# Four engine lists rearranged: each engine runs the same pieces in another order per step

## Chip, cores and metric

The kernel runs on one Trainium2 chip, one program on each of its 8 cores, with no exchange between them. The metric is the device time of one launch, in microseconds (us), of the slowest core.

## What is computed

The input x is (4, 1024, 128). First one causal attention over the sequence (one head of 128), added to x and normalised. Then six layers, each of this form, and a last normalisation:

```python
x = attn_layer(shift_tokens(x), Wqkv[i], q_scale[i], k_scale[i], Wo[i]) + x   # 16 heads of 64
x = ffn_layer(shift_tokens(x), ln_g[i], ln_b[i], W1[i], b1[i], W2[i], b2[i]) + x
...
q, k = l2norm(q) * qs, l2norm(k) * ksc          # then rotary, with a scale per position
sim  = q @ k over the own and the previous window of 32 tokens, * 8, masked, softmax, @ v
ffn  = (a * gelu(gate)) @ W2, with (a, gate) = layernorm(x) @ W1
```

`shift_tokens` takes half of the features from the token before. Everything is fp32; the large products are made of three products of rounded high and low parts.

## The kernel before

Each core computes 640 tokens of one sequence, as 5 tiles of 128 tokens per layer, 30 tiles T = 0 to 29 in all (T modulo 5 is the tile's place in its layer). The attention half of a layer goes tile by tile. The feed-forward half goes in chunks f = 0 to 17, three per layer, of 2, 2 and 1 tiles; a layer's chunks are worked on beside tiles with T modulo 5 = 4, 1 and 3 (the last two are tiles of the next layer). Tiles with T modulo 5 = 0 or 2 have no chunk beside them.

There are no loops on the chip. For each engine, Python walks a list of pieces once per step s and writes out the instructions of each piece; `at_tile(s - 7, add_k)` writes the piece for tile s - 7 if there is such a tile, `at_chunk` does so for the chunk that is due at that step, `at_weights` for a weight piece of a layer. An engine runs its instructions in exactly this order and waits at semaphores; a step number means nothing to another engine. So a constant added to all offsets of one list changes nothing, and the list may be read as a ring: what counts is which piece comes before which, and by how many tiles the pieces on one engine lag one another.

The pieces that matter below, by engine (the line is that of the profile):

- **TensorE (PE)**: `mean` (L688), `variance` (L694) and `spread` (L701) are the three products of a chunk's layernorm; `project_k`, `project_q` (L619 to L621) the projections; `turn_p`, `turn_k`, `turn_q`, `turn_o` (all L598) transposes of the probabilities, of k, q and of the attention output, in halves 0 and 1; `weigh` (L671) probabilities times v, `scores` (L659), `outputs` (L680), `up` and `down` the feed-forward products. Transposes and values share two PSUM banks in turn, so each waits until the one before the last was copied out.
- **VectorE (DVE)**: `sum_q` (L1073), `scale_k` (L1086, k times its norm, both operands in SBUF), `add_eps` (L1145, reads what `variance` made), `diagonal` (L1151, identity times the reciprocal deviation, both in SBUF; `spread` waits for it), `normed` (L1159), `low_part` (L1164; `up` waits for it), `rotate_k0`, `rotate_k1`, `rotate_q0`, `rotate_q1` (L1036, L1040), `inverse` (L1116), `floor_q` (L1081), `floor_k` (L1077), `share` (L1122; `scores` of half 0 wait for it), `bias` (L1100), `fetch` (L1016, L1017), `next_rot` (L345), and at the end of the program `last_sum` (L1188 to L1196) and `last_normed` (L1204).
- **GpSimd (POOL)**: `deviation` (L496, a power of -0.5 on 128x2, between `add_eps` and `diagonal`), `norm_k` and `norm_q` (L472, L477, the same on 128x16), `add_k` and `add_q` (L481, L485, sums of 128x1024 after the rotations), `split_weights` (L339, low part of one weight piece: K, Q, W1 or V, each once per layer for the next layer).
- **ScalarE (ACT)**: `exps` (L894), copies out of PSUM, `square_k`, `gain` (L905, L906, after `normed`), `gates` (L913), `round_weights` (L332, ahead of the split of the same piece).
- The queue of SP issues the moves of v into `vbd` and the loads of weight pieces; its order is not in these lists, but each load of a weight piece waits for a split.

The chain of a chunk's layernorm on which the prediction turns is: `variance` (PE), `add_eps` (DVE), `deviation` (POOL), `diagonal` (DVE), `spread` (PE), `normed` (DVE), `gain` (ACT), `low_part` (DVE), `up` (PE).

Of the kernel before, what the change touches and what calls it, by code (L numbers as in the profile page):

```python
# [33 lines left out]
ALL = LAYERS * TILES  # L34
# [22 lines left out]
def build(nc, t):  # L57
    ctx = ExitStack()
    with ctx:
# [131 lines left out]
        K_PIECE, Q_PIECE, W1_PIECE, V_PIECE = range(4)  # L191
        PIECES = 4
        PIECE_STEP = {K_PIECE: -4, Q_PIECE: -3, W1_PIECE: -2, V_PIECE: 0}

        STEPS = range(-3, ALL + 20)

        def tile_at(s, behind):
            return s - behind if 0 <= s - behind < ALL else None
# [179 lines left out]
        with nc.Block() as block:  # L378
# [50 lines left out]
            def _(pool):  # L429
# [72 lines left out]
                        nc.gpsimd.tensor_tensor(rs1[:, tile:tile + n], ve1[:, tile:tile + n], half[:, 0:n], ALU.pow).then_inc(f_rs, 1)  # L502

                for s in STEPS:
                    at_weights(s - 7, split_weights, V_PIECE)
                    at_chunk(s - 15, last_deviation)
                    at_weights(s - 8, split_weights, K_PIECE)
                    at_tile(s - 7, add_k)
                    at_weights(s - 8, split_weights, W1_PIECE)
                    at_tile(s - 7, add_q)  # L510
                    at_tile(s - 7, norm_k)
                    at_chunk(s - 6, squares)
                    at_chunk(s - 6, deviation)
                    at_weights(s - 8, split_weights, Q_PIECE)
                    if s == -3:
                        rest_of_first()
                    at_tile(s - 7, norm_q)

            @block.tensor
            def _(pe):  # L520
# [217 lines left out]
                        mm.then_inc(f_turned, 1)  # L738

                for s in STEPS:  # L740
                    at_chunk(s, mean)
                    at_tile(s - 1, turn_q, 0)
                    at_tile(s, project_k)
# [9 lines left out]
                    at_tile(s - 2, weigh)  # L753
                    at_tile(s - 1, turn_q, 1)
                    at_chunk(s, up, 0)
                    at_chunk(s, up, 1)
                    at_tile(s - 1, scores, 0)
                    if s == -3:
                        rest_of_first()
                    at_tile(s - 2, turn_o, 0)  # L760
                    at_tile(s - 2, turn_o, 1)
                    at_tile(s - 1, scores, 1)
                    at_chunk(s, up, 2)
                    at_tile(s - 2, outputs)
                    at_tile(s, values, 0)
                    at_chunk(s, down)
                    at_tile(s, values, 1)

            @block.scalar
            def _(act):  # L770
# [144 lines left out]

                fetch(0)
                for s in STEPS:
                    at_tile(s, copy_k, 0)
                    at_weights(s, round_weights, W1_PIECE)
                    at_tile(s - 2, next_wo)  # L920
                    at_tile(s + 1, square_q)
                    at_weights(s + 1, round_weights, Q_PIECE)
                    at_tile(s, copy_k, 1)
                    at_tile(s, copy_q, 1)
                    at_tile(s + 2, fetch_one_of, 1)
                    at_tile(s + 2, fetch_one_of, 3)
                    at_chunk(s + 1, gates, 0)
                    at_tile(s - 1, copy_o, 0)
                    at_tile(s - 1, copy_o, 1)
                    at_tile(s + 1, carry_k)  # L930
                    at_weights(s + 2, round_weights, K_PIECE)
                    at_chunk(s + 1, gates, 1)
                    at_chunk(s + 1, gates, 2)
                    at_tile(s, exps, 0)
                    if s == -3:
                        rest_of_first()
                    at_tile(s + 2, fetch_one_of, 4)
                    at_tile(s + 1, copy_v, 0)
                    at_tile(s + 2, fetch_one_of, 0)
                    at_tile(s + 2, fetch_one_of, 2)  # L940
                    at_tile(s, exps, 1)
                    at_chunk(s + 1, next_ff)
                    at_tile(s + 1, copy_q, 0)
                    at_tile(s, copy_p, 0)
                    at_tile(s, copy_p, 1)
                    at_tile(s + 2, square_k)
                    at_weights(s + 2, round_weights, V_PIECE)
                    at_chunk(s + 2, gain)

            @block.vector  # L950
            def _(dve):
# [252 lines left out]
                            nc.vector.tensor_scalar(x, x, ag1[:, i, 0:1], rs1[:, i:i + 1], ALU.subtract, ALU.mult).then_inc(f_out, 1)  # L1204

                for s in STEPS:
                    at_tile(s - 9, fetch_one_of, 2)
                    at_chunk(s - 16, last_normed)
                    at_tile(s - 9, fetch_one_of, 0)
# [16 lines left out]
                    at_tile(s - 10, top, 0)  # L1226
                    at_tile(s - 9, rotate_q1)
                    at_tile(s - 10, bias, 0)
                    at_chunk(s - 13, last_sum)
                    at_chunk(s - 9, hidden, 0)  # L1230
                    at_tile(s - 9, sum_k)
                    at_tile(s - 10, top, 1)
                    at_chunk(s - 9, hidden, 1)
                    at_chunk(s - 9, hidden, 2)
                    at_tile(s - 9, next_rot)
                    at_tile(s - 9, floor_k)
                    at_tile(s - 11, add_x)
                    at_chunk(s - 8, shift)
                    at_chunk(s - 9, add_y)
                    at_tile(s - 10, bias, 1)  # L1240
                    at_tile(s - 8, fetch_one_of, 1)
                    at_tile(s - 8, fetch_one_of, 3)
                    at_tile(s - 9, copy_v, 1)
                    at_tile(s - 8, fetch_one_of, 4)


def first_token(half):
# [89 lines left out]
```

## Time and profile before

| what | value |
|---|---|
| time, 3 runs | median 674.26 us (673.37 to 735.35) |
| the profiled execution | 672.7 us, slowest core 6 with a span of 670.8 us |
| spans of the 8 cores | 664.9 to 670.8 us |
| mean granted TensorE clock | 0.957 to 0.969 |
| busy, core 6 | PE 578.9, DVE 526.8, ACT 519.4, POOL 422.9 us |

The span runs from the first to the last instruction of a core; 1.9 us of the execution lie outside the slowest span. The first attention takes some 45 us, then a layer repeats almost unchanged every 98.5 to 99 us. Busy shares are means over stretches with different limits; the rows below are therefore taken from single steps.

### The profile page before, as it was taken

To read this page: it belongs to the slowest core of one execution; us is meant where nothing else is said; L and a number is where in the kernel's file an instruction comes from. 1 tells how busy PE (TensorE), PEld (TensorE's weight loads), DVE (VectorE), ACT (ScalarE), POOL (GpSimd) and SP (SyncE) were. 2 spreads that over 40 slices of the span, in tenths; PEclk is the share of its full clock that TensorE was granted. 3 is DMA by queue.
4 is the path that set the end of the run, shared out by engine and by line. 5 is a ranking of instruction groups with operands and counts; after the bars stand their busy time and mean duration, and the time that the engine had idled before them with its cause. 6 is when DMAs were issued, how large, how long until landed. Compare 5 with 4: busy or idle time off the path is not lost.

```text
span 670.8 us, 18098 instructions; the slowest of 8 cores (664.9 to 670.8 us)
## 1 busy us (share of the span) xinstructions
PE 578.9 (86%) x6615; PEld 466.1 (69%) x6615; DVE 526.8 (79%) x932; ACT 519.4 (77%) x1115; POOL 422.9 (63%) x204
## 2 busy tenths in 40 slices
PE   5956798999897989998989998899998899999774
PEld 2745576777786777776777777677777677777563
DVE  0858788887888888887888887887988897988434
ACT  3524877888887989887989897888896989798641
POOL 7527767586667676776675866675767674666101
PEclk9977898999999999998999998999998999999885
DMA  8222422343422442423342423342413222321200
GB/s 224 80 79 56 123 61 57 91 108 85 116 65 67 108 108 68 116 61 89 93 111 69 117 51 96 97 108 71 116 49 93 67 58 52 89 61 42 64 1 21
DMA packets 34593, 55.11 MB, mean 82 GB/s; under 512 B 9806, under 2 KB 14156, under 8 KB 34508
## 3 DMA queue, kind: packets, MB, share of 16 engines
q1 hardware_dynamic: 31258, 50.45, 29.6%
q10 hardware_dynamic: 3250, 3.52, 1.9%
q8 instruction: 55, 0.90, 0.6%
q14 instruction: 30, 0.25, 0.1%
HBM read 22.14 MB, written 0.33 MB: 34 GB/s over the span
## 4 chain that ended last, share of the span: by engine, by line
PE 43%; DVE 19%; issue 13%; POOL 13%; ACT 10%; DMA 1%; SPq 0%; ACTq 0%; DVEq 0%; POOLq 0%
PE ps L598 9%; PE ps L671 7%; POOL rn L472 6%; PE ps L659 6%; ACT prob L894 4%; POOL rstd L496 4%; DVE t L1040 3%; PE ps L619 3%; DVE mx L1092 3%; DVE ss L1068 3%; PE ps L621 3%; PE ps L620 3%; DVE sqc L1151 3%; DVE on L1122 2%; PE ps L714 2%
## 5 line engine op out<-in xcount | busy, mean ns | idle before, releaser
L894 ACT ACTIVATE prob<-ps,nb,rn 128x64 f32<-128x64 f32 x480 | 148.6, 419 | 6.5 <-DVE nb L1100 5.8
L477 POOL TENSOR_TENSOR rn<-ss,half 128x16 f32<-128x16 f32 x30 | 87.1, 2904 | 88.1 <-DVE ss L1081 88.1
L485 POOL TENSOR_TENSOR t<-t 128x1024 f32<-128x1024 f32 x30 | 71.0, 2366 | 47.7 <-DVE t L1040 47.7
L472 POOL TENSOR_TENSOR rn<-ss,half 128x16 f32<-128x16 f32 x30 | 87.3, 2908 | 17.5 <-DVE ss L1077 16.0
L1036 DVE TENSOR_TENSOR t<-ps,rot 128x1024 f32<-128x1024 f32 x60 | 73.1, 1219 | 26.5 <-ACT sq L845 17.8
L598 PE MATMUL ps<-ident,t 128*128 128x128 f32 x480 | 75.6, 293 | 20.3 <-ACT vsb L874 9.6
L598 PEld LDWEIGHTS ps<-ident,t 128*128 128x128 f32 x480 | 56.3, 149 | 39.2 <-issue 29.0
L481 POOL TENSOR_TENSOR t<-t 128x1024 f32<-128x1024 f32 x30 | 71.4, 2380 | 12.3 <-DVE t L1040 12.0
L1040 DVE TENSOR_TENSOR t<-ps,rot 128x512 f32<-128x512 f32 x120 | 76.7, 680 | 0.0
L868 ACT COPY kpad<-ps 64x512 f32<-64x512 f32 x120 | 69.1, 576 | 3.2 <-PE ps L598 1.7
L659 PE MATMUL ps<-kpad,qT 128*32 128x128 f32 x1920 | 64.9, 276 | 0.0
L671 PE MATMUL ps<-vbd,pT 128*32 128x128 f32 x1920 | 61.3, 282 | 0.7 <-DVE ysh L1159 0.7
L671 PEld LDWEIGHTS ps<-vbd,pT 128*32 128x32 f32 x1920 | 53.0, 113 | 12.1 <-issue 10.8
L619 PE MATMUL ps<-wqk_lo,xs_hi 128*128 128x512 f32 x120 | 56.6, 471 | 4.9 <-DVE xs_lo L1017 4.9
L680 PE MATMUL ps<-oT,wo 128*128 128x128 f32 x480 | 60.1, 278 | 0.7 <-ACT oT L828 0.7
L659 PEld LDWEIGHTS ps<-kpad,qT 128*32 128x32 f32 x1920 | 48.8, 109 | 16.3 <-issue 16.3
L680 PEld LDWEIGHTS ps<-oT,wo 128*128 128x128 f32 x480 | 56.0, 192 | 3.5 <-issue 3.5
L1092 DVE TENSOR_REDUCE mx<-ps 128x8 f32<-128x512 f32 x60 | 41.1, 685 | 20.4 <-PE ps L659 20.4
L828 ACT COPY pT<-ps 128x512 f32<-128x512 f32 x60 | 32.3, 589 | 27.3 <-PE ps L598 27.3
L621 PE MATMUL ps<-wqk_hi,xs_hi 128*128 128x512 f32 x120 | 48.9, 407 | 0.0
L620 PE MATMUL ps<-wqk_hi,xs_lo 128*128 128x512 f32 x120 | 48.8, 407 | 0.0
L828 ACT COPY oT<-ps 128x512 f32<-128x512 f32 x60 | 32.2, 590 | 15.3 <-PE ps L598 14.5
(130 smaller groups left out, 1391.3 us busy)
## 6 DMA issues: line engine op xcount, KB each, us to landing
vbd<-vsb SPq DMA_DIRECT2D x480, 64.0 KB, 2.0
raw<-in_wqkv SPq DMA_DIRECT2D x18, 512.0 KB, 4.1
rot<-in_rot SPq DMA_DIRECT2D x6, 640.0 KB, 4.9
wo<-in_wo ACTq DMA_DIRECT2D x5, 512.0 KB, 4.4
raw<-in_w SPq DMA_DIRECT2D x6, 341.0 KB, 3.3
qk_sc<-in_qk_sc SPq DMA_DIRECT2D x6, 128.0 KB, 5.1
w<-in_w ACTq DMA_DIRECT2D x5, 128.0 KB
t<-in_xT SPq DMA_DIRECT2D x1, 512.0 KB, 3.4
```

The lines of the kernel that those rows point to most:

```text
L472: nc.gpsimd.tensor_tensor(rn[:, T % 2, 1, :], ss[:, T % 2, 1, :], half[:, :], ALU.pow).then_inc(k_norm, 1)
L477: nc.gpsimd.tensor_tensor(rn[:, T % 2, 0, :], ss[:, T % 2, 0, :], half[:, :], ALU.pow).then_inc(q_norm, 1)
L481: nc.gpsimd.tensor_tensor(t1[:, 1, :], t1[:, 1, :], t2[:, 1, :], ALU.add).then_inc(k_added, 1)
L485: nc.gpsimd.tensor_tensor(t1[:, 0, :], t1[:, 0, :], t2[:, 0, :], ALU.add).then_inc(q_added, 1)
L598: mm = nc.tensor.transpose(ps[:, bank, m * P:(m + 1) * P], src[:, o:o + P], ident[:, :])
L619: nc.tensor.matmul(ps[:, bank, :], xs_hi[:, T % 2, :], lo, start=True, stop=False)
L659: mm = nc.tensor.matmul(ps[w * WIN:(w + 1) * WIN, 4 + j, (m % 4) * P:(m % 4 + 1) * P], qT[:, T % 2, m, w * WIN:(w + 1) * WIN], kpad[:, m, ...
L671: mm = nc.tensor.matmul(ps[w * WIN:(w + 1) * WIN, 4 + m // 4, (m % 4) * P:(m % 4 + 1) * P], pT[:, m, w * WIN:(w + 1) * WIN], vbd[:, T % 2, ...
L680: mm = nc.tensor.matmul(ps[:, 1, 0:P], wo[:, m, :], oT[:, m, :], start=(m == 0), stop=(m == PAIRS - 1))
L894: e = nc.scalar.activation(prob[:, n * DH:(n + 1) * DH], banks(4, 2)[:, n * DH:(n + 1) * DH], ACT.Exp, bias=nb[:, T % 2, n:n + 1], scale=r ...
L1036: nc.vector.tensor_tensor(by_head(t1[:, g, :]), src, cos, ALU.mult).then_inc(done, 1)
L1040: nc.vector.tensor_tensor(by_head(t2[:, g, :])[:, :, e:e + DH // 2], src[:, :, DH // 2 - e:DH - e], sin, ALU.mult).then_inc(done, 1)
```

## The change

No operation, wait, buffer or load is changed. The lists of POOL, PE, ACT and DVE are written in another order, with other offsets, and the range of steps is longer (a step in which no piece is due writes nothing). With the constant offsets taken out, this is what differs in order:

- POOL: the split of Q stood behind `deviation` and ahead of `norm_q`; it now stands between `add_k` and `add_q`. The split of W1 stood between `add_k` and `add_q` and now stands behind `add_q`. K and V keep their places. `norm_q` now follows `deviation` directly. `last_deviation` comes 4 steps sooner in its list.
- PE: both `turn_p` come ahead of `project_q` of half 0; `spread` comes behind `turn_k` of half 0 and no longer ahead of it; `last_turn` is a little later. All else keeps its order.
- DVE: `scale_k` comes ahead of `add_eps`; `floor_q` comes ahead of `diagonal`; `low_part` comes behind `rotate_k1`, then `inverse`, then `share`; `hidden` of part 1 and `top` of half 1 come ahead of `sum_k`; `floor_k` behind `add_x`; the `fetch` for tiles with T modulo 5 = 2 ahead of `copy_v`; `next_rot` 3 steps sooner; the three `last_sum` and `last_normed` stand behind all other work.
- ACT: `gain` comes behind `copy_k` of half 0; `gates` of part 1 ahead of both `copy_o`; `fetch` for T modulo 5 = 1 and 3 ahead of `square_q`; the rounding of K and of Q one step later, that of W1 behind `gates` of part 1.

```diff
-                STEPS = range(-3, ALL + 20)
+                STEPS = range(-3, ALL + 86)
 # POOL
-                    at_weights(s - 7, split_weights, V_PIECE)
-                    at_chunk(s - 15, last_deviation)
-                    at_weights(s - 8, split_weights, K_PIECE)
-                    at_tile(s - 7, add_k)
-                    at_weights(s - 8, split_weights, W1_PIECE)
-                    at_tile(s - 7, add_q)
-                    at_tile(s - 7, norm_k)
-                    at_chunk(s - 6, squares)
-                    at_chunk(s - 6, deviation)
-                    at_weights(s - 8, split_weights, Q_PIECE)
-                    at_tile(s - 7, norm_q)
+                    at_chunk(s - 54, squares)
+                    at_chunk(s - 54, deviation)
+                    at_tile(s - 55, norm_q)
+                    at_weights(s - 54, split_weights, V_PIECE)
+                    at_weights(s - 55, split_weights, K_PIECE)
+                    at_chunk(s - 58, last_deviation)
+                    at_tile(s - 54, add_k)
+                    at_weights(s - 55, split_weights, Q_PIECE)
+                    at_tile(s - 54, add_q)
+                    at_weights(s - 55, split_weights, W1_PIECE)
+                    at_tile(s - 54, norm_k)
 # PE, from variance to weigh
-                    at_chunk(s, variance)
-                    at_tile(s, project_q, 0)
-                    at_tile(s - 2, turn_p, 0)
-                    at_chunk(s - 4, last_turn)
-                    at_tile(s - 2, turn_p, 1)
-                    at_chunk(s, spread)
-                    at_tile(s - 1, turn_k, 0)
-                    at_tile(s - 1, turn_k, 1)
-                    at_tile(s, project_q, 1)
+                    at_chunk(s - 33, variance)
+                    at_tile(s - 35, turn_p, 0)
+                    at_tile(s - 35, turn_p, 1)
+                    at_tile(s - 33, project_q, 0)
+                    at_chunk(s - 37, last_turn)
+                    at_tile(s - 34, turn_k, 0)
+                    at_chunk(s - 33, spread)
+                    at_tile(s - 34, turn_k, 1)
+                    at_tile(s - 33, project_q, 1)
...
 # DVE, from centre to rotate_q0
-                    at_chunk(s - 9, centre)
-                    at_tile(s - 10, sum_q)
-                    at_chunk(s - 9, add_eps)
-                    at_tile(s - 10, scale_k)
-                    at_chunk(s - 9, diagonal)
-                    at_tile(s - 11, total)
-                    at_chunk(s - 9, normed)
-                    at_tile(s - 11, inverse)
-                    at_tile(s - 10, floor_q)
-                    at_tile(s - 9, rotate_k0)
-                    at_chunk(s - 9, low_part)
-                    at_tile(s - 9, rotate_k1)
-                    at_tile(s - 11, share)
-                    at_tile(s - 9, rotate_q0)
+                    at_chunk(s - 43, centre)
+                    at_tile(s - 44, sum_q)
+                    at_tile(s - 44, scale_k)
+                    at_chunk(s - 43, add_eps)
+                    at_tile(s - 44, floor_q)
+                    at_chunk(s - 43, diagonal)
+                    at_tile(s - 45, total)
+                    at_chunk(s - 43, normed)
+                    at_tile(s - 43, rotate_k0)
+                    at_tile(s - 43, rotate_k1)
+                    at_chunk(s - 43, low_part)
+                    at_tile(s - 45, inverse)
+                    at_tile(s - 45, share)
+                    at_tile(s - 43, rotate_q0)
...
 # DVE, ahead of that
+                    at_tile(s - 41, next_rot)
+                    at_chunk(s - 73, last_sum)
+                    at_chunk(s - 82, last_normed)
 # ACT, around gain and the rounding
+                    at_tile(s - 13, square_k)
+                    at_weights(s - 13, round_weights, V_PIECE)
+                    at_tile(s - 14, copy_k, 0)
+                    at_tile(s - 16, next_wo)
+                    at_chunk(s - 13, gain)
...
+                    at_tile(s - 14, copy_k, 1)
+                    at_weights(s - 14, round_weights, Q_PIECE)
+                    at_tile(s - 14, copy_q, 1)
+                    at_chunk(s - 13, gates, 0)
+                    at_chunk(s - 13, gates, 1)
+                    at_weights(s - 14, round_weights, W1_PIECE)
+                    at_tile(s - 15, copy_o, 0)
+                    at_weights(s - 13, round_weights, K_PIECE)
+                    at_tile(s - 15, copy_o, 1)
```

## Rows read from the trace of the kernel before

**Rows 1.** Stretches from a chunk's variance to the next turn_q, core 6; columns as headed.

```profile
core 6: us, PE busy (x) PEld busy (x) DVE busy (x) ACT busy (x) POOL busy (x), PEclk, DMA share, GB/s
106.78:130.19 23.41, 20.12 (x220) 16.87 (x218) 18.16 (x29) 16.39 (x31) 14.72 (x7) 0.85 0.35 92
206.91:227.63 20.72, 17.37 (x219) 14.45 (x218) 18.00 (x28) 16.46 (x32) 14.79 (x7) 1.00 0.40 104
304.41:326.49 22.08, 18.72 (x220) 15.90 (x218) 18.10 (x28) 17.11 (x33) 14.78 (x7) 0.92 0.37 98
403.22:425.34 22.12, 18.76 (x219) 15.96 (x218) 18.17 (x28) 16.58 (x32) 14.80 (x7) 0.92 0.38 97
502.14:524.31 22.17, 18.82 (x219) 16.00 (x218) 18.19 (x28) 17.10 (x33) 14.78 (x7) 0.92 0.29 74
601.02:619.60 18.58, 17.36 (x220) 14.46 (x218) 14.49 (x27) 15.82 (x32) 12.20 (x5) 1.00 0.24 58
```

**Rows 2.** Waits of PE: total us, times, longest.

```profile
PE ps L701 <- DVE sqc L1151: 21.7, 17, 2.9
```

**Rows 3.** Timeline of DVE, 300 to 317 us: start, length, idle before.

```profile
302.80 1.21 DVE L1073 TENSOR_REDUCE ss<-sq 128x16 f32<-128x1024 f32 x1
304.95 0.16 DVE L1145 TENSOR_SCALAR var<-ps 128x2 f32<-128x2 f32 x1 [0.94 <-PE ps L694]
305.03 1.23 DVE L1086 TENSOR_TENSOR t<-t,rn 128x1024 f32<-128x1024 f32 x1
306.85 2.56 DVE L1151 TENSOR_TENSOR sqc<-ident,rstd 128x256 f32<-128x256 f32 x1 [0.59 <-POOL rstd L496]
...
311.06 0.25 DVE L1116 RECIPROCAL rden<-den 128x16 f32<-128x16 f32 x1
```

**Rows 4.** Timeline of POOL, 282 to 330 us.

```profile
296.25 2.36 POOL L485 TENSOR_TENSOR t<-t 128x1024 f32<-128x1024 f32 x1 [2.35 <-DVE t L1040]
...
305.19 1.62 POOL L496 TENSOR_TENSOR rstd<-var,half 128x2 f32<-128x2 f32 x1 [1.62 <-DVE var L1145]
306.79 2.34 POOL L339 TENSOR_TENSOR wqk_lo<-raw,wqk_hi 128x1024 fp32r<-128x1024 f32 x1
311.41 2.90 POOL L477 TENSOR_TENSOR rn<-ss,half 128x16 f32<-128x16 f32 x1 [2.29 <-DVE ss L1081]
```

**Rows 5.** Timeline of all engines, 600.9 to 606 us, last layer.

```profile
600.50 1.02 ACT L894 ACTIVATE prob<-ps,nb,rn 128x64 f32<-128x64 f32 x3
...
601.02 0.50 PE L694 MATMUL ps<-mean_c,sqc 128*128 128x1 f32 x4
...
602.16 1.04 PE L598 MATMUL ps<-ident,prob 128*128 128x128 f32 x8
...
603.46 0.43 DVE L1151 TENSOR_TENSOR sqc<-ident,rstd 128x256 f32<-128x256 f32 x1 [0.59 <-POOL rstd L496]
...
603.94 0.71 PE L701 MATMUL ps<-sqc,ones 128*128 128x128 f32 x4 [0.73 <-DVE sqc L1151]
...
604.48 1.04 PE L598 MATMUL ps<-ident,t 128*128 128x128 f32 x8
```

**Rows 6.** Timeline, 636 to 642 us, behind the last tile's scale_k.

```profile
638.69 0.70 POOL L496 TENSOR_TENSOR rstd<-var,half 128x2 f32<-128x2 f32 x1 [0.94 <-DVE var L1145]
```

**Rows 7.** Timeline of PE, 246 to 257 us, T modulo 5 = 1.

```profile
249.92 0.71 PE L701 MATMUL ps<-sqc,ones 128*128 128x128 f32 x4 [0.74 <-DVE sqc L1151]
```

**Rows 8.** Timeline, 282 to 297 us, T modulo 5 = 3.

```profile
287.11 0.49 PE L701 MATMUL ps<-sqc,ones 128*128 128x128 f32 x2 [0.46 <-DVE sqc L1151]
```

**Rows 9.** Timeline, 663 to 672 us, the end of the program.

```profile
664.98 0.49 DVE L1188 TENSOR_TENSOR xnat<-ps,xnat 128x128 f32<-128x128 f32 x2
...
666.18 0.60 DVE L1204 TENSOR_SCALAR xnat<-xnat,ag,rs 128x128 f32<-128x128 f32 x2
```

**Rows 10.** Timeline, 84 to 89 us: DVE under a power of POOL.

```profile
86.56 2.91 POOL L472 TENSOR_TENSOR rn<-ss,half 128x16 f32<-128x16 f32 x1
...
86.60 0.20 DVE L1100 SCALAR_TENSOR_TENSOR nb<-mx,rn 128x8 f32<-128x8 f32 x1
86.73 0.27 DVE L1016 TENSOR_TENSOR xs_lo<-xT,xs_hi 64x128 fp32r<-64x128 f32 x1
```

More of the change, by code:

```diff
@@ L752, in _ @@
-                    at_tile(s, project_q, 1)
[L753 to L757, printed above, removed]
+                    at_tile(s - 34, values, 0)
+                    at_chunk(s - 34, down)
+                    at_tile(s - 34, values, 1)
+                    at_chunk(s - 33, mean)
+                    at_tile(s - 34, turn_q, 0)
+                    at_tile(s - 33, project_k)
@@ new lines, in _ @@
+                    at_chunk(s - 33, variance)
[7 more added lines that the diff above has]
+                    at_tile(s - 33, project_q, 1)
+                    at_tile(s - 35, weigh)
+                    at_tile(s - 34, turn_q, 1)
@@ L758, in _ @@
+                    at_chunk(s - 33, up, 0)
+                    at_chunk(s - 33, up, 1)
+                    at_tile(s - 34, scores, 0)
+                    at_tile(s - 35, turn_o, 0)
+                    at_tile(s - 35, turn_o, 1)
+                    at_tile(s - 34, scores, 1)
+                    at_chunk(s - 33, up, 2)
+                    at_tile(s - 35, outputs)
                     if s == -3:
                         rest_of_first()
-                    at_tile(s - 2, turn_o, 0)
-                    at_tile(s - 2, turn_o, 1)
@@ L762, in _ @@
[L762 to L767, printed above, removed]
             @block.scalar
@@ L917, in _ @@
                 for s in STEPS:
[L918 to L934, printed above, removed]
+                    at_tile(s - 15, copy_p, 1)
+                    at_tile(s - 13, square_k)
+                    at_weights(s - 13, round_weights, V_PIECE)
+                    at_tile(s - 14, copy_k, 0)
@@ L938, in _ @@
[L938 to L948, printed above, removed]
+                    at_chunk(s - 13, gates, 0)
@@ new lines, in _ @@
+                    at_chunk(s - 13, gates, 1)
[3 more added lines that the diff above has]
+                    at_tile(s - 15, copy_o, 1)
+                    at_tile(s - 13, carry_k)
+                    at_chunk(s - 13, gates, 2)
+                    at_tile(s - 14, exps, 0)
+                    at_tile(s - 12, fetch_one_of, 4)
+                    at_tile(s - 13, copy_v, 0)
@@ L950, in _ @@
+                    at_tile(s - 12, fetch_one_of, 2)
+                    at_tile(s - 12, fetch_one_of, 0)
+                    at_tile(s - 14, exps, 1)
+                    at_tile(s - 13, copy_q, 0)
+                    at_tile(s - 14, copy_p, 0)
+                    at_chunk(s - 13, next_ff)
             @block.vector
@@ L1206, in _ @@
                 for s in STEPS:
-                    at_tile(s - 9, fetch_one_of, 2)
-                    at_chunk(s - 16, last_normed)
-                    at_tile(s - 9, fetch_one_of, 0)
-                    at_chunk(s - 9, centre)
-                    at_tile(s - 10, sum_q)
-                    at_chunk(s - 9, add_eps)
+                    at_tile(s - 45, top, 0)
+                    at_tile(s - 44, rotate_q1)
+                    at_tile(s - 45, bias, 0)
+                    at_chunk(s - 44, hidden, 0)
@@ L1213, in _ @@
+                    at_chunk(s - 73, last_sum)
+                    at_chunk(s - 44, hidden, 1)
+                    at_tile(s - 45, top, 1)
+                    at_tile(s - 44, sum_k)
+                    at_chunk(s - 44, hidden, 2)
+                    at_tile(s - 41, next_rot)
+                    at_tile(s - 46, add_x)
+                    at_tile(s - 44, floor_k)
                     if s == -3:
                         rest_of_first()
-                    at_tile(s - 10, scale_k)
-                    at_chunk(s - 9, diagonal)
@@ L1228, in _ @@
[L1228 to L1244, printed above, removed]
+                    at_chunk(s - 43, shift)
+                    at_chunk(s - 44, add_y)
+                    at_chunk(s - 82, last_normed)
+                    at_tile(s - 45, bias, 1)
+                    at_tile(s - 43, fetch_one_of, 1)
@@ new lines, in _ @@
+                    at_tile(s - 43, fetch_one_of, 3)
+                    at_tile(s - 43, fetch_one_of, 2)
+                    at_tile(s - 44, copy_v, 1)
+                    at_tile(s - 43, fetch_one_of, 0)
+                    at_tile(s - 43, fetch_one_of, 4)
+                    at_chunk(s - 43, centre)
[4 more added lines that the diff above has]
+                    at_chunk(s - 43, diagonal)
```

9 lines of the change are left out of this document (3 added, 6 removed).

## The prediction

> **What bounds the kernel now.** I read the windows first, then the waits of PE, then the timelines of DVE and POOL around the longest wait. In the six windows [rows 1], one per layer, all from the variance product of a layer's first chunk to the next turn_q, PE is busy for 17.4 to 20.1 us of 18.6 to 23.4 us: PE is the bound, and only what makes it wait or slows its clock counts. The six windows hold the same PE instructions (218 to 220), but the last layer needs 18.58 us and the five others 20.72 to 23.41 us. The list of waits names the reason: the longest in total is spread waiting for diagonal, 21.7 us in 17 times [rows 2].
>
> In the slow windows the timelines show why. diagonal takes 2.56 us [rows 3], against 0.43 us in the last layer [rows 5]. It starts 0.06 us behind the split of Q on POOL (306.79, for 2.34 us) [rows 4] and ends 0.28 us behind that split's end. Both read two operands of SBUF, and the later one stood still until the earlier was through. The last layer has no next layer's Q to split. In four of the five windows the wait also costs clock: after an idle time of up to 2.9 us [rows 2] the granted clock, a mean over the levels of 2.4 and 1.2 GHz, is 0.85 or 0.92 there, and 1.00 (2.4 GHz throughout) in the window of 20.72 us and in that of the last layer [rows 1]. So the excess over 18.58 us is 2.14 us of pure wait in the second window and 3.50 to 4.83 us where the clock fell after it.
>
> **The change part by part.**
>
> *The split of Q leaves that place.* It goes behind add_k and ahead of add_q, earlier in the same round of the list than diagonal. Its gain is the sum of the excesses over the last layer's window [rows 1]: 4.83 + 2.14 + 3.50 + 3.54 + 3.59 = 17.6 us. Its cost in the new place: POOL idles there, 2.35 us ahead of add_q [rows 4], and the split takes 2.34 us, so add_q starts within 0.1 us of where it did. Beside it DVE runs rotations, which read one operand from PSUM and are not held. Without that cover it would delay add_q by up to 2.3 us in 5 steps. The ring is safe behind it too: the load of the V piece waits for the split and stands ahead of a move of v on SP's queue, and now both come sooner. W1's split behind add_q falls into the idle time ahead of norm_k in its step: 0. K and V keep their neighbours: 0.
>
> *scale_k ahead of add_eps.* Before, scale_k starts with deviation and deviation takes 1.62 us (305.19 to 306.81), ending 0.55 us behind scale_k's end at 306.26 [rows 3, 4]. Where no scale_k stands beside it, at the end of the program, the same form takes 0.70 us [rows 6]. So deviation, too, stood still under a VectorE instruction with two SBUF operands, for 0.92 us. In the new order scale_k follows sum_q at once: sum_q ends at 304.01, scale_k by 305.2, add_eps by 305.3, deviation (0.70) by 306.1, diagonal (0.43) by 306.55. The variance product begins 2.92 us ahead of spread in the undisturbed case [rows 5], which in this window would be 304.41 and 307.33; diagonal is now ready some 0.7 us sooner.
>
> *turn_p, project_q and turn_k ahead of spread.* PE's own way from variance to spread is then: variance and project_q 1.14 us (602.16 less 601.02), eight transposes of turn_p about 0.9, four of turn_k about 0.45, 2.5 us in all, against 2.92 now [rows 5]. Exps delay turn_p by about 0.2 us: they end at 601.52, variance and its issue at about 601.4 [rows 5]. So spread starts at 2.7 behind variance, does not wait, and only one turn_k instead of two lies behind it: 0.2 + 0.45 = about 0.7 us per chunk beside T modulo 5 = 4, six of them: 4.2 us. Beside T modulo 5 = 1 the wait is 0.74 us now [rows 7]; there I take 0.6 for five chunks (3.0 us), since by my count of POOL's order variance comes some 0.15 us later there. Beside T modulo 5 = 3 the wait is 0.46 us [rows 8], and I take 0.4 for five chunks (2.0 us). In steps without a chunk the transposes of k no longer wait for a copy but turn_p waits for exps instead: 0, within 0.1 us per step either way.
>
> *low_part, inverse and share behind rotate_k1.* low_part comes 1.2 us later and share 0.25 us later (the reciprocal's length) [rows 3]. By my count up finds low_part ready with about 0.1 us to spare and scores find share ready with 0.2. This is the tightest place; if the margins are gone it costs what the third item gains.
>
> *gain behind copy_k, gates 1 ahead of copy_o, later rounding, next_rot sooner.* ACT waits for normed now and does copy_k in that time instead; the others move into idle time of ACT and DVE: 0.
>
> *The end.* last_sum of the first chunk (a two-tile last_sum takes 1.2 us, from 664.98 to the last_normed at 666.18) now stands behind the last add_y, with all last_normed behind all last_sum, so the last last_normed and the stores come about 1.2 us later [rows 9].
>
> The sum: -17.6 - 4.2 - 3.0 - 2.0 + 1.2 = -25.6 us. Made against the profiled execution's own 672.7 us it gives 647.1 us. That execution is 1.6 us below the median of 674.26 us, so the forecast is 648.7 us.
>
> *A rule against it.* In the new list norm_q follows deviation at once, in the very moment in which diagonal starts. What the trace shows: norm_k, the same power on 128x16, begins at 86.56, and bias, with two SBUF operands, begins at 86.60 and takes 0.20 us, then fetch 0.27 us, all inside norm_k's 2.91 us [rows 10]. So a power gives DVE way after some 0.05 us, unlike a split. The Trainium skill, page "SBUF — State Buffer", section "Who interferes with whom", says of the port pair of the two engines: "Whoever issues first gets the shared pair for the whole instruction". For the split and for scale_k the trace agrees (2.56 and 1.62 us); for the powers it does not (0.20 us inside 2.91). By that rule diagonal would wait for all of norm_q and the sum would end at the first rival's 691 us, not at 648.7.
>
> **The rivals.**
>
> *The power holds diagonal (slower).* norm_q takes 2.90 us [rows 4]. If diagonal had to wait for it, spread would come 2.9 + 0.43 us behind deviation, some 2.6 us behind PE, in each of the 16 chunks inside the layers: 16 x 2.6 = 42 us without any loss of clock, so 648.7 + 42 = 691 us. It makes the kernel slower than before once the hold is over 25.6 / 16 = 1.6 us plus the 0.3 us that diagonal has in hand. For it speaks that POOL starts first, as the split did; against it rows 10. A reciprocal held by add_k (2.4 us long, released by the same rotate_k1) would be alike, 16 x 2.1 = 34 us; no row shows a reciprocal under a sum.
>
> *DVE takes the gain back.* The margins of 0.1 to 0.2 us at up and scores are smaller than my error. If up or scores wait by as much as spread was hastened, only the split's move counts: -17.6 + 1.2 = -16.4, 657.9 us. For it: DVE has little idle time around rotate_k0 to share [rows 3]. Against it: its pieces there are released by turn_k, which itself comes sooner.
>
> *Only the pure wait comes back.* If PE's clock falls as before, because another wait of 2 us or more stands somewhere in the step (Q's split late, add_q late), the split is worth 2.14 x 5 = 10.7 us, and with the end 9.5: 664.8 us, within 2%. The same result follows if the split of Q collides in its new place with bias or fetch.
>
> **How the numbers follow.** A measurement of this kernel can tell a change from none at about 2%, 13.5 us. The forecast of 648.7 (644 to 655) has 0.55; DVE taking the gain back, 657.9 (655 to 660.8), 0.21; the pure wait alone or less, 661 to 688, 0.14; the holding power or reciprocal, over 688, 0.10. The first two are faster by over 2%: 0.76; the third is the same: 0.14; the last is slower: 0.10. The range of 643 to 665 us holds the first two and a third of the third: it leaves out about 0.2.
>
> **What would show it.** After: no diagonal of 2.5 us; deviation at 0.7 us in all chunks; spread following turn_k without an idle of PE; the window from variance to the next turn_q at about 17.9 us in every layer, at clock 1.00; the split of Q between add_k and add_q with add_q not later; up and scores without waits for low_part and share over 0.2 us. The prediction is wrong if diagonal or inverse take over 2 us anywhere, if PE shows a new wait in each chunk step, or if the clock stays at 0.92 in these windows.

## The result and the profile after

The changed kernel takes 649.85 us (median of 4 runs, 648.95 to 650.25) against 674.25 us; the ratio is 0.9635, with a 95% interval of 0.9619 to 0.9651. The forecast was 648.7 us. The profiled execution took 648.95 us, with a span of 647.1 us on its slowest core, core 4; all rows of after are from that core. The medians below include one run each of kernel 2, of kernel 8 and of the changed kernel run again, and one of the kernel before on two chips, in which some cores ran longer at a lower granted clock (in kernel 8 four cores at 0.87 to 0.91 against 0.96 to 0.97); this moves the medians by at most 0.5 us, and the ratios leave these runs out.

First the windows, from a chunk's variance to the next turn_q, as [rows 1]: the lines of 106.71, 200.02, 294.11, 388.30, 482.11 and 576.01 are the six beside T modulo 5 = 4, and two more follow beside T modulo 5 = 1 (238.21) and 3 (275.07).

```profile
core 4: us, PE busy (x) PEld busy (x) DVE busy (x) ACT busy (x) POOL busy (x), PEclk, DMA share, GB/s
106.71:124.41 17.70, 17.26 (x220) 14.42 (x218) 15.32 (x28) 16.17 (x31) 11.96 (x6) 1.00 0.29 66
200.02:218.76 18.74, 17.63 (x220) 14.52 (x218) 14.71 (x27) 16.47 (x32) 12.02 (x6) 1.00 0.30 73
294.11:312.67 18.56, 17.62 (x220) 14.51 (x218) 14.96 (x27) 16.88 (x33) 12.12 (x6) 1.00 0.31 75
388.30:406.77 18.47, 17.63 (x219) 14.53 (x218) 14.73 (x27) 16.46 (x32) 12.02 (x6) 1.00 0.31 76
482.11:500.67 18.56, 17.63 (x219) 14.51 (x218) 14.97 (x27) 16.87 (x33) 12.13 (x6) 1.00 0.26 63
576.01:594.47 18.46, 17.46 (x219) 14.49 (x218) 14.32 (x27) 15.81 (x31) 11.14 (x5) 1.00 0.26 63
...
238.21:255.85 17.64, 17.15 (x218) 14.54 (x219) 15.43 (x27) 15.99 (x30) 9.86 (x5) 1.00 0.35 88
275.07:292.24 17.17, 16.43 (x216) 13.64 (x217) 14.80 (x31) 16.22 (x32) 13.42 (x6) 1.00 0.35 90
```

All windows stand at a clock of 1.00 now. But of the six beside T modulo 5 = 4 only the first has the length that was forecast (about 17.9); the other five stayed near 18.5, the length of before's undisturbed last layer.

The waits of PE (total us, times, longest) show that the wait of [rows 2], 21.7 us in 17 times, is down to one of 0.9 us in the last chunk, and what PE waits for now. The wait for share (L1122) is 10.7 us in 13 times before; it stands in steps without a chunk, and each is some 0.1 us longer now:

```profile
PE ps L655 <- DVE on L1122: 12.0, 13, 0.9
...
PE ps L694 <- POOL sqc L490: 5.4, 12, 1.2
...
PE ps L598 <- ACT prob L894: 4.3, 13, 1.7
...
PE ps L598 <- ACT pT L828: 2.9, 6, 0.7
...
PE ps L680 <- ACT oT L828: 1.0, 1, 1.0
...
PE ps L701 <- DVE sqc L1151: 0.9, 1, 0.9
```

On POOL (start, length, idle before in brackets), norm_k beside T modulo 5 = 1, and below it a chunk beside T modulo 5 = 4, as [rows 4]:

```profile
234.65 2.93 POOL L472 TENSOR_TENSOR rn<-ss,half 128x16 f32<-128x16 f32 x1 [0.32 <-DVE ss L1077]
...
283.29 2.37 POOL L339 TENSOR_TENSOR wqk_lo<-raw,wqk_hi 128x1024 fp32r<-128x1024 f32 x1
285.93 2.36 POOL L485 TENSOR_TENSOR t<-t 128x1024 f32<-128x1024 f32 x1 [0.27 <-DVE t L1040]
...
295.13 0.70 POOL L496 TENSOR_TENSOR rstd<-var,half 128x2 f32<-128x2 f32 x1 [1.72 <-DVE var L1145]
295.80 2.90 POOL L477 TENSOR_TENSOR rn<-ss,half 128x16 f32<-128x16 f32 x1
...
301.23 2.50 POOL L481 TENSOR_TENSOR t<-t 128x1024 f32<-128x1024 f32 x1 [2.53 <-DVE t L1040]
```

The split of Q ends at 285.66, and add_q still waits 0.27 us for DVE: the new place costs nothing. deviation takes 0.70 us instead of 1.62. On DVE, as [rows 3]:

```profile
293.77 1.22 DVE L1086 TENSOR_TENSOR t<-t,rn 128x1024 f32<-128x1024 f32 x1
294.90 0.15 DVE L1145 TENSOR_SCALAR var<-ps 128x2 f32<-128x2 f32 x1
...
295.87 0.43 DVE L1151 TENSOR_TENSOR sqc<-ident,rstd 128x256 f32<-128x256 f32 x1 [0.73 <-POOL rstd L496]
...
301.40 0.24 DVE L1116 RECIPROCAL rden<-den 128x16 f32<-128x16 f32 x1
```

diagonal takes 0.43 us and starts 0.07 us behind norm_q, inside that power's 2.90 us. inverse takes 0.24 us inside add_k's 2.50 us. So neither of the two holds that the first rival needed is there.

On PE, spread (L701) beside T modulo 5 = 1, 3 and 4, as [rows 7, 8, 5]; it follows turn_k 0 without idle time. The last row is turn_k 1, which waits:

```profile
240.72 0.65 PE L701 MATMUL ps<-sqc,ones 128*128 128x128 f32 x4
...
277.36 0.39 PE L701 MATMUL ps<-sqc,ones 128*128 128x128 f32 x2
...
296.82 0.61 PE L701 MATMUL ps<-sqc,ones 128*128 128x128 f32 x4
297.89 0.63 PE L598 MATMUL ps<-ident,t 128*128 128x128 f32 x4 [0.47 <-ACT pT L828]
```

Why it waits stands in the timeline of ACT (ACTq is its queue of DMA issues):

```profile
295.40 0.59 ACT L828 COPY pT<-ps 128x512 f32<-128x512 f32 x1 [0.32 <-PE ps L598]
295.42 0.41 ACTq L317 DMA_DIRECT2D w<-in_w  x1
295.86 0.62 ACTq L318 DMA_DIRECT2D w<-in_w  x1
296.51 0.56 ACTq L319 DMA_DIRECT2D vec<-in_vec  x1
297.16 0.59 ACT L828 COPY pT<-ps 128x512 f32<-128x512 f32 x1 [1.18 <-issue]
```

next_ff, which loads the next layer's feed-forward weights with three DMA issues, stood in the lists of both kernels; the change moved it from behind exps 1 to between the two copies of p. The list of changes ahead of the prediction doesn't name this move. The second copy starts 1.18 us late, and turn_k 1 needs the bank that it empties. The first window (106.71) has no next_ff beside it, since a layer's last chunk issues it and no layer stands ahead of the first, and has the forecast length.

At the end, the last add_y (L1176) and the last_normed (L1204), as [rows 9]: 4.98 us from the start of the one to the end of the other.

```profile
639.48 0.35 DVE L1176 SCALAR_TENSOR_TENSOR xT<-ps,vec,yT 128x128 f32<-128x128 f32 x1 [1.76 <-PE ps L725]
...
643.10 1.36 DVE L1204 TENSOR_SCALAR xnat<-xnat,ag,rs 128x128 f32<-128x128 f32 x5
```

### The profile page after: what moved, and what is told of

It is laid out like the page before. It is cut to its first block, busy times and chain, and to the rows that moved or that the text cites. A ratio compares the mean times of both kernels' runs of the same rounds, so it can differ in the third digit from the quotient of the medians.

```text
span 647.1 us, 18098 instructions; the slowest of 8 cores (643.1 to 647.1 us)
## 1 busy us (share of the span) xinstructions
PE 571.1 (88%) x6615; PEld 457.9 (71%) x6615; DVE 513.5 (79%) x932; ACT 521.0 (81%) x1115; POOL 410.2 (63%) x204
## 4 chain that ended last, share of the span: by engine, by line
PE 55%; ACT 18%; issue 11%; DVE 8%; POOL 6%; ACTq 1%; DMA 1%; SPq 0%; DVEq 0%; POOLq 0%
PE ps L598 14%; ACT prob L894 10%; PE ps L659 8%; PE ps L671 6%; PE ps L680 6%; POOL rn L472 4%; PE ps L619 3%; PE ps L620 3%; PE ps L621 3%; DVE on L1122 2%; PE ps L655 2%; PE ps L714 2%; ACT L894 2%; DVE t L1040 2%; PE ps L716 2%
## 5 line engine op out<-in xcount | busy, mean ns | idle before, releaser
L598 PE MATMUL ps<-ident,t 128*128 128x128 f32 x480 | 72.8, 279 | 17.1 <-ACT vsb L874 9.3
L598 PEld LDWEIGHTS ps<-ident,t 128*128 128x128 f32 x480 | 54.0, 141 | 37.4 <-issue 24.4
L671 PEld LDWEIGHTS ps<-vbd,pT 128*32 128x32 f32 x1920 | 52.1, 112 | 11.3 <-issue 10.3
L1092 DVE TENSOR_REDUCE mx<-ps 128x8 f32<-128x512 f32 x60 | 41.3, 689 | 18.5 <-PE ps L659 18.5
L828 ACT COPY pT<-ps 128x512 f32<-128x512 f32 x60 | 33.5, 588 | 21.7 <-PE ps L598 15.6
L828 ACT COPY oT<-ps 128x512 f32<-128x512 f32 x60 | 32.7, 593 | 17.5 <-PE ps L598 17.5
```

What stands on the lines that cost most here:

```text
L598: mm = nc.tensor.transpose(ps[:, bank, m * P:(m + 1) * P], src[:, o:o + P], ident[:, :])
L671: mm = nc.tensor.matmul(ps[w * WIN:(w + 1) * WIN, 4 + m // 4, (m % 4) * P:(m % 4 + 1) * P], pT[:, m, w * WIN:(w + 1) * WIN], vbd[:, T % 2, ...
```

## Experiments

The theory: the split of Q held diagonal, scale_k held deviation, and with PE's own work ahead of spread the chunk steps are bound by PE; next_ff is the piece that the prediction missed. The rivals: the gain comes from the rest of the lists; or the parts beside the split of Q are worth nothing. Every kernel's gain is counted against runs of the kernel before on the same chip. The rows are from core 5 of kernels 1 and 5, core 2 of kernel 2, core 4 of kernel 3, core 7 of kernels 4 and 8 and core 1 of kernels 7, 10 and 11; windows given without a row are from core 6 of kernel 6, core 4 of kernel 9 and the same cores of the others.

| kernel | us | before, same chip | gain, us | ratio (95% interval) |
|---|---|---|---|---|
| changed kernel | 649.85 | 674.25 | 24.4 | 0.9635 (0.9619 to 0.9651) |
| changed kernel, run again | 651.37 | 673.74 | 22.4 | 0.9661 (0.9642 to 0.968) |
| 1: before, split of Q moved alone | 656.57 | 672.42 | 15.9 | 0.9765 (0.9746 to 0.9784) |
| 2: after, split of Q put back | 656.99 | 672.42 | 15.4 | 0.9769 (0.9745 to 0.9793) |
| 3: after, scale_k put back | 655.25 | 672.42 | 17.2 | 0.9742 (0.9719 to 0.9765) |
| 4: after, next_ff put back | 647.88 | 672.42 | 24.5 | 0.9637 (0.9618 to 0.9655) |
| 5: as 4, last sums put back too | 646.74 | 673.74 | 27.0 | 0.9594 (0.9576 to 0.9612) |
| 6: after, spread ahead of turn_k 0 | 655.58 | 673.74 | 18.2 | 0.9729 (0.9716 to 0.9743) |
| 7: after, low_part put back | 660.86 | 673.73 | 12.9 | 0.9812 (0.9791 to 0.9833) |
| 8: after, turn_p behind project_q 0 | 660.66 | 673.73 | 13.1 | 0.9805 (0.9784 to 0.9826) |
| 9: as 2, next_ff put back too | 656.06 | 673.74 | 17.7 | 0.974 (0.9726 to 0.9753) |
| 10: as 7, gain put back too | 656.27 | 673.49 | 17.2 | 0.9746 (0.9721 to 0.977) |
| 11: after, gain put back | 655.86 | 673.49 | 17.6 | 0.9736 (0.972 to 0.9751) |

**1. The split of Q alone.**

```diff
 # POOL, kernel before
+                    at_weights(s - 8, split_weights, Q_PIECE)
                     at_tile(s - 7, add_q)
...
                     at_chunk(s - 6, deviation)
-                    at_weights(s - 8, split_weights, Q_PIECE)
...
                     at_tile(s - 7, norm_q)
```

> The kernel before, with one line moved: the split of Q stands ahead of add_q and no longer between deviation and norm_q. Theory (the split's place is worth 17.6 us, since diagonal no longer stands still under it and PE's clock no longer falls after the wait): 674.25 - 17.6 = 656.7 us, no diagonal over 0.5 us, and all six windows from variance to turn_q beside T modulo 5 = 4 at 18.6 us. Rival 1 (only the pure wait of 2.14 us comes back, five times): 663.5 us. Rival 2 (the move of the split is all that the change gains): 650 us.

The run took 656.57 us. One of its six windows beside T modulo 5 = 4, the others alike (18.55 to 18.62):

```profile
298.83:317.43 18.60, 17.37 (x219) 14.47 (x218) 15.88 (x28) 17.00 (x33) 12.49 (x6) 1.00 0.33 86
```

The five layers before the last hold now what only the last layer held before [rows 1]: the sum of their windows fell from 110.50 to 92.98, by 17.5 us. Of it 15.9 us arrive in the time. In the two profiled executions the rest lies ahead of the first window, which starts at 108.16 us here and at 106.78 in the core of before; from there to the end of the span it is 546.5 against 564.0 us.

**2. The split of Q put back, all else changed.**

```diff
                     at_chunk(s - 54, deviation)
+                    at_weights(s - 56, split_weights, Q_PIECE)
                     at_tile(s - 55, norm_q)
...
                     at_tile(s - 54, add_k)
-                    at_weights(s - 55, split_weights, Q_PIECE)
```

> The changed kernel with the split of Q back between deviation and norm_q, all other lists as changed. Theory: diagonal stands still under the split again (2.3 to 2.6 us, five times), spread waits about 2 us for it and the clock may fall after that, so 10 to 17 us are lost: 660 to 667 us; the rest of the change keeps some 7 to 10 us against the kernel before. Rival (the rest of the lists gains nothing by itself): 674 us. Rival (in the new order PE has enough other work to hide the held diagonal): 650 to 653 us.

Window and timeline of the third layer:

```profile
297.97:317.48 19.51, 17.53 (x219) 14.48 (x218) 17.11 (x27) 16.98 (x33) 14.52 (x7) 1.00 0.40 103
```

```profile
299.60 2.36 POOL L339 TENSOR_TENSOR wqk_lo<-raw,wqk_hi 128x1024 fp32r<-128x1024 f32 x1
299.66 2.58 DVE L1151 TENSOR_TENSOR sqc<-ident,rstd 128x256 f32<-128x256 f32 x1 [0.73 <-POOL rstd L496]
...
302.29 0.71 PE L701 MATMUL ps<-sqc,ones 128*128 128x128 f32 x4 [1.44 <-DVE sqc L1151]
```

diagonal is held again, 2.58 us, so the mechanism is shown both ways. But the loss is smaller than the theory had: PE has turn_p, project_q and turn_k to do meanwhile, waits 1.44 us instead of up to 2.9, and the clock stays at 1.00 (only the first layer's window, after a wait of 2.08 us, has 0.92 and takes 21.26 us; on the other seven cores it takes 19.7 to 19.8 us after the same wait). The split alone gains 15.9 us and the rest alone 15.4, and both together 22.4 to 24.4: some 7 to 9 us are the same time, won by either.

**3. scale_k put back.**

```diff
-                    at_tile(s - 44, scale_k)
                     at_chunk(s - 43, add_eps)
+                    at_tile(s - 44, scale_k)
```

> The changed kernel with scale_k behind add_eps again. Theory (deviation stands still under scale_k): deviation takes 1.6 us again instead of 0.7 in the chunks inside the layers, diagonal comes 0.25 to 0.5 us behind PE, spread waits that long 16 times: 3 to 6 us slower, 653 to 656 us. Rival (deviation's length has another cause, or spread has room for it): deviation stays at 0.7 us or the time stays at 649.9 us.

In the timeline of POOL deviation is long again, as in [rows 4]:

```profile
299.13 1.63 POOL L496 TENSOR_TENSOR rstd<-var,half 128x2 f32<-128x2 f32 x1 [1.61 <-DVE var L1145]
```

spread then starts 3.03 us behind variance beside T modulo 5 = 1 instead of 2.51, and the windows there are 18.2 instead of 17.6. Beside 3 they are 17.5 instead of 17.2 to 17.4, and the first window beside 4 is 18.1 instead of 17.7. It costs 5 to 7 us of the gain.

**4 and 5. next_ff put back, then the last sums too.**

```diff
 # ACT, 4 and 5
                     at_tile(s - 14, exps, 1)
+                    at_chunk(s - 13, next_ff)
...
                     at_tile(s - 14, copy_p, 0)
-                    at_chunk(s - 13, next_ff)
 # DVE, 5 alone
+                    at_chunk(s - 48, last_sum)
...
-                    at_chunk(s - 73, last_sum)
...
-                    at_chunk(s - 82, last_normed)
...
+                    at_chunk(s - 50, last_normed)
```

> The changed kernel with next_ff (three loads issued from ScalarE's queue, once per layer) behind the second half of exps, as in the kernel before, and no longer between the two copy_p. Theory (the issue of the loads, some 1.2 us, holds copy_p of half 1, and turn_k of half 1 waits for its bank, which is why the windows beside T modulo 5 = 4 take 18.5 us in five layers and 17.7 us in the one that has no next_ff): each of the five windows falls to 17.7 us, 4 us less in all, 645.9 us. Rival (the wait only moves on to the next piece, rotate_k0 or up): 649 to 650 us.

> The changed kernel with next_ff behind exps and with last_sum and last_normed back between the other pieces, as in the kernel before. Theory: 0.8 us in each of six windows (4 to 5 us in all) and 1.2 us at the end, 5 to 6 us faster than the changed kernel on the same chip, ratio to before 0.954 to 0.956. Rival (ScalarE's loads and the end are hidden elsewhere): within 1.5 us of the changed kernel, 0.961 to 0.965.

> The changed kernel itself once more, so that the next kernels are compared on one chip: a ratio of 0.963 to the kernel before, as measured first (0.9635).

Window of the third layer and ACT in kernel 4: the issues now lie beside exps (292.42 to 294.91), both copies run as one, and the window has the forecast length (17.71 to 17.81 in all six).

```profile
294.41:312.22 17.81, 17.25 (x220) 14.44 (x218) 15.18 (x27) 16.95 (x33) 12.02 (x6) 1.00 0.30 72
```

```profile
292.45 0.39 ACTq L317 DMA_DIRECT2D w<-in_w  x1
...
295.71 1.13 ACT L828 COPY pT<-ps 128x512 f32<-128x512 f32 x2 [0.33 <-PE ps L598]
```

The windows settle the cause: the six take 106.7 us instead of 110.5. In the time of kernel 4 alone its gain can't be told from nothing, since the ratios overlap. Kernel 5 shows it: it ran on one chip with the changed kernel and is 4.6 us faster, 646.74 against 651.37 us, with ratios whose intervals lie apart. It beats both kernels. That is less than the 5 to 6 us that were expected, as both parts are smaller: some 3 to 4 us in the windows and 0.8 at the end. The changed kernel's second ratio, 0.9661, is above its first and above what was expected, though their intervals overlap; so its gain is given as 22.4 to 24.4 us. The end of kernel 5, for the 4.98 us of after:

```profile
637.72 0.35 DVE L1176 SCALAR_TENSOR_TENSOR xT<-ps,vec,yT 128x128 f32<-128x128 f32 x1 [1.76 <-PE ps L725]
...
641.58 0.34 DVE L1204 TENSOR_SCALAR xnat<-xnat,ag,rs 128x128 f32<-128x128 f32 x1 [0.19 <-POOL rs L502]
```

That is 4.20 us: the late last sums cost 0.8 us.

**6. spread ahead of turn_k 0.**

```diff
-                    at_tile(s - 34, turn_k, 0)
                     at_chunk(s - 33, spread)
+                    at_tile(s - 34, turn_k, 0)
```

> The changed kernel with spread ahead of turn_k of half 0 again. Theory (turn_k covers what is left of the wait for diagonal): beside T modulo 5 = 4 diagonal is ready before PE and nothing changes; beside 1 PE waits about 0.4 us and beside 3 about 0.3 us: 5 x 0.4 + 5 x 0.3 = 3.5 us slower than the changed kernel. Rival (with deviation short the place of spread no longer matters): 0 to 1 us.

It is 4.2 us slower than the changed kernel on the same chip. The windows beside T modulo 5 = 1 are 18.05 to 18.08 and those beside 3 17.5 to 17.75, some 0.3 to 0.45 longer. Of those beside 4 the five with next_ff are unchanged, as turn_k 1 waits for the copy there anyway; the first, without it, is 0.4 longer as well (18.08 against 17.70), where the expectation had no loss beside 4.

**7. low_part put back between the two rotations of k.**

```diff
                     at_tile(s - 43, rotate_k0)
-                    at_tile(s - 43, rotate_k1)
                     at_chunk(s - 43, low_part)
+                    at_tile(s - 43, rotate_k1)
```

> The changed kernel with low_part put back between rotate_k 0 and rotate_k 1 on VectorE. The theory holds that behind rotate_k 1 low_part (ends 0.06 us ahead of up 0 in the changed kernel) costs nothing: the time stays that of the changed kernel within 1.5 us, ratio to the kernel before 0.962 to 0.968, and rotate_k 1, now 0.3 us later, has cover. The rival, that the tight margin at up holds TensorE in the chunk steps, would make this run faster by 0.1 to 0.3 us in each of 18 chunks, 2 to 5 us, ratio 0.957 to 0.960.

Neither the theory nor its rival held: the kernel loses 10 us of its gain. Timelines of DVE and PE beside T modulo 5 = 1, and the list of PE's waits:

```profile
341.10 0.43 DVE L1164 TENSOR_TENSOR xn_lo<-xn,xn_hi 128x256 fp32r<-128x256 f32 x1 [0.40 <-ACT xn L906]
341.44 1.28 DVE L1040 TENSOR_TENSOR t<-ps,rot 128x512 f32<-128x512 f32 x2
...
342.87 0.36 PE L714 MATMUL ps<-xn_hi,w_lo 128*128 128x256 f32 x1 [0.44 <-DVE t L1040]
```

```profile
PE ps L714 <- DVE t L1040: 8.9, 16, 1.0
```

low_part waits 0.40 us for gain, which now stands behind copy_k 0 on ACT. rotate_k1 comes that much and low_part's own length later, and up waits for rotate_k1 (it takes a PSUM bank that the rotations of k read), not for low_part: 8.9 us in 16 chunk steps, a wait that neither before nor after has.

**8. turn_p behind project_q 0.**

```diff
                     at_chunk(s - 33, variance)
+                    at_tile(s - 33, project_q, 0)
                     at_tile(s - 35, turn_p, 0)
                     at_tile(s - 35, turn_p, 1)
-                    at_tile(s - 33, project_q, 0)
```

> The changed kernel with both turn_p put back behind project_q 0 on TensorE (still ahead of turn_k 0 and spread). The theory holds that what counts is that about 2.5 us of TensorE work lies between variance and spread, not its order: the time stays within 2 us of the changed kernel's, ratio 0.962 to 0.969, the windows from variance to the next turn_q within 0.2 us. The rival, that turn_p had to come first because ScalarE's copies of p gate turn_k 1, would make every chunk step longer by 0.3 to 0.5 us, 16 times, 5 to 8 us, ratio 0.971 to 0.976.

Here the rival held, and for more than its number: 10 us. PE and ACT beside T modulo 5 = 1, and PE's waits:

```profile
336.85 1.07 ACT L828 COPY pT<-ps 128x512 f32<-128x512 f32 x2 [1.71 <-PE ps L598]
```

```profile
337.58 0.63 PE L598 MATMUL ps<-ident,t 128*128 128x128 f32 x4 [0.38 <-ACT pT L828]
```

```profile
PE ps L598 <- ACT pT L828: 14.4, 34, 0.8
```

The copies of p start 1.94 us behind variance (334.91) instead of 1.2; ACT stands idle 1.71 us until then, turn_k 0 waits for the first copy, and all that stands behind the copies on ACT is late: the list has 34 waits of a transpose for a copy of p, 14.4 us, where after has 6 and 2.9. They stand in steps without a chunk too, which the rival had left out.

**9. The split of Q and next_ff both put back.** The edits of 2 and 4 in one kernel.

> The changed kernel with the split of Q back between deviation and norm_q, and next_ff behind exps. Theory (the wait for the held diagonal and the wait for copy_p behind next_ff lie side by side in the same stretch of PE, so that either one hides part of the other): as slow as with the split back alone, within 1.5 us, ratio to before 0.975 to 0.978, windows beside T modulo 5 = 4 at 19.4 us. Rival (the two waits add up): 4 us faster than with the split back alone, ratio 0.970 to 0.972.

656.06 us, against 656.99 us of kernel 2 on another chip, with a ratio between the two expectations. The time alone doesn't decide, but the windows do: the five with a split of Q take 99.25 us together, as in kernel 2 (99.21), and only the last layer's, which has no split, falls, from 18.43 to 17.81. So the two waits lie over each other: a spread that waits 1.4 to 2.1 us for diagonal also covers the late copy.

**10 and 11. gain put back ahead of copy_k 0, with the edit of 7 and alone.**

```diff
 # ACT, 10 and 11; 10 has the edit of 7 as well
+                    at_chunk(s - 13, gain)
                     at_tile(s - 14, copy_k, 0)
...
-                    at_chunk(s - 13, gain)
```

> The changed kernel with two moves undone together: low_part between rotate_k 0 and rotate_k 1 on VectorE, and gain ahead of copy_k 0 on ScalarE. The theory says that low_part alone cost 10 us since it came to wait there 0.40 us for gain, and rotate_k 1, 0.74 us late, held up 0 by 0.44 us in 16 chunk steps; with gain sooner the wait of low_part is gone, rotate_k 1 is 0.34 us late and ends when up 0 starts, so most of the loss comes back: 650 to 654 us, ratio 0.965 to 0.971, against 0.981 with low_part alone. The rival, that the length of low_part ahead of rotate_k 1 is the cost, keeps 0.978 to 0.982.

> The changed kernel with gain put back ahead of copy_k 0 on ScalarE alone. The theory, as the prediction had it, says that the move of gain is worth nothing by itself: within 2 us of the changed kernel, ratio 0.962 to 0.969. The rival says that ScalarE, waiting 0.6 us for normed with copy_k 0 behind it, brings copy_k 1 later than scores 0: 0.1 to 0.5 us in each of 16 chunk steps, 2 to 8 us, ratio 0.967 to 0.976.

Kernel 10 takes 4.6 us less than 7, and the same as 11. Its low_part starts without idle time:

```profile
338.15 0.43 DVE L1164 TENSOR_TENSOR xn_lo<-xn,xn_hi 128x256 fp32r<-128x256 f32 x1
```

So low_part's old place costs 10 us with gain late and 0.4 us (656.27 less 655.86) with gain early: the wait counts, not the length. Both runs came out above the theory's 654, since gain's old place costs 5 to 7 us by itself, as its rival said. In kernel 11, ACT and PE beside T modulo 5 = 1, and PE's waits:

```profile
339.70 0.60 ACT L905 ACTIVATE xn_hi<-ysh,vec 128x256 fp32r<-128x256 f32 x1 [0.73 <-issue]
```

```profile
348.80 1.46 PE L680 MATMUL ps<-oT,wo 128*128 128x128 f32 x11 [0.39 <-ACT oT L828]
```

```profile
PE ps L680 <- ACT oT L828: 4.4, 9, 1.0
...
PE ps L598 <- ACT kpad L868: 1.6, 6, 0.4
```

ACT stands idle ahead of gain, and what it lost there comes back as late copies: outputs wait 4.4 us in 9 times (after: 1.0 in 1).

## Why the prediction was right or wrong

The total was right (24.4 us against 25.6), and so was the mechanism that carries most of it. Below that total one term failed, two were too small, and two moves that were costed at nothing turned out to carry part of the gain; that the sum came so close is in part luck, as the misses cancel.

- *The split of Q leaves that place, -17.6:* right. Moved alone it takes 17.5 us out of the windows and 15.9 out of the time.
- *Its new place costs nothing:* right, add_q still waits 0.27 us for DVE.
- *scale_k ahead of add_eps:* right; deviation is 0.70 us, and 1.63 with scale_k put back.
- *turn_p, project_q and turn_k ahead of spread beside T modulo 5 = 4, -0.7 x 6 = -4.2:* this is the step that failed. The six windows are 110.49 us together, against 111.60 in kernel 1: 1.1 us instead of 4.2. Only the first gained (0.85). In the other five the three DMA issues of next_ff kept copy_p 1 back (by 1.18 us in the third layer). The spread itself came as forecast, 2.71 us behind variance for 2.7 and without a wait; what failed is that one turn_k behind it was taken to follow freely. The prediction put ACT's moves at 0 and went through them without this one. With next_ff back the windows are 17.7 to 17.8, 106.7 us together, and the term is 4.9 us.
- *The same beside T modulo 5 = 1 and 3, -3.0 and -2.0:* undersized. From kernel 1 to after the five windows of each kind fall by 5.2 and 3.4 us (93.38 to 88.15, 89.81 to 86.39). All three kinds together make 9.7 us for 9.2 forecast: the misses cancel. Outside the windows some 2 us were given back, 0.8 of them at the end. variance now waits for POOL's squares 12 times instead of 4, 5.4 us instead of 2.4: 0.4 us beside T modulo 5 = 1, where 0.15 was forecast, and 0.3 beside 3. In both kinds norm_k, ahead of squares on POOL, waits 0.32 us for floor_k (L1077, the row of 234.65), where before it started 0.11 us behind the end of add_q (243.30 and 243.19); the change puts floor_k behind add_x. No run has floor_k alone put back, so this cause is argued and not shown.
- *low_part, inverse and share behind rotate_k1, 0; gain behind copy_k, 0:* no new wait came, and the one for share in steps without a chunk grew by 0.1 us each, 1.3 us in all, so little was lost, as forecast. But "0" hid what they do. They are what lets the gain of the other moves pass: with low_part put back 10 us are lost, with gain put back 5 to 7. The rival that DVE takes the gain back (657.9 us) is close to what kernel 7 turned out to be (660.86 us), by a wait of up for rotate_k1 that the prediction didn't name.
- *The end, +1.2:* 0.8 (4.98 less 4.20 us).
- *The power holds diagonal:* refuted, 0.43 us under norm_q (0.30 in chunks of one tile) in all 16 chunk steps. *Only the pure wait comes back:* refuted, the clock is 1.00 in all 16 windows.

The single losses of the kernels 2, 3, 6, 7, 8 and 11, counted from the mean gain of the changed kernel (23.4 us), are 8.0, 6.2, 5.2, 10.5, 10.3 and 5.8 us: 46 us, twice the whole gain. The moves beside the split of Q bring 6.5 to 8.5 us together, and of the five kernels with one of them undone (3, 6, 7, 8 and 11) two, 7 and 8, are slower than the split of Q alone. The other moves of the change (the split of W1, hidden and top, floor_k, gates, the fetches, next_rot, the rounding) were not undone one by one, so what each is worth is not shown.

## What to carry to other kernels

Take as a move's size neither its gain alone nor its loss when undone, but ask which wait ends last once the others are gone: here undoing any of six moves brought one back. When a list is rewritten, read each moved line for the DMAs that it issues on a computing engine's queue, and put such lines behind a long instruction already queued there. A piece that costs nothing where it stands may still cost 10 us elsewhere, if it waits there with work behind it.

## What the runs showed of the hardware

- VectorE and GpSimd held each other only for some instructions. A split of 128x1024 (2.36 us) held diagonal to 2.58 us, and scale_k held deviation to 1.63 us instead of 0.70; but norm_q, a power of 2.90 us on 128x16 that began 0.07 us ahead of diagonal, left it at 0.43 us. The Trainium skill, page "SBUF — State Buffer", section "Who interferes with whom", says that a VectorE instruction with two SBUF inputs contends with a GpSimd instruction that reads SBUF. The split over diagonal and scale_k over deviation agree with it; norm_q over diagonal doesn't.
- Three DMA issues on ScalarE's queue took 0.41, 0.62 and 0.56 us and kept the next copy back by 1.18 us where it had work queued for only 0.59 us; beside 2.5 us of exps the same issues kept nothing back.
- The same idle time did not always cost clock. In before, TensorE waited 2.87 us at spread in each of five windows; the granted clock of the window was 0.85 or 0.92 in four and 1.00 in the second [rows 1]. In kernel 2 waits of 1.36 to 1.50 us left it at 1.00 in four layers, and one of 2.08 us went with 0.92 in the first layer of core 2.
